# The end of the first layer of a four-layer convolution kernel: where half one's last projections land, and when they are added

### What does this kernel compute?

```python
def _L0_conv_ref(x, q_w, q_dw, kv_w, kv_dw, ln_w, ln_b, proj_w, proj_b):
    q = conv2d(conv2d(x, q_w, 0), q_dw, 1, groups=c)
    kv = conv2d(conv2d(x, kv_w, 0), kv_dw, 3, groups=2 * c)
    k, v = (kv[:, :c], kv[:, c:])
    qp = patchify(q, PATCH)          # PATCH = 8
    kp = patchify(k, PATCH)
    of = jnp.fft.fft2(qp) * jnp.fft.fft2(kp)
    out = jnp.fft.ifft2(of).real.astype(x.dtype)
    out = unpatchify(out)
    mu = out.mean(axis=1, keepdims=True)
    var = ((out - mu) ** 2).mean(axis=1, keepdims=True)
    out = (out - mu) / jnp.sqrt(var + 1e-05) * ln_w + ln_b
    out = out * v
    return conv2d(out, proj_w, 0) + proj_b
```

### Which lines change?

Half one's projections go to banks 0 and 1 for all four blocks (`proj_bank`), so blocks 2 and 3 wait for half two's variances of blocks 0 and 1. Half two's transposes share banks 2 and 3 (`zt_bank`), so those of blocks 2 and 3 wait for the copies of 0 and 1. The inverses of half two's blocks 2 and 3 no longer wait for an add. VectorE's adds of blocks 2 and 3 move from either side of `scale(1, 1)` to behind the last `scale`, and TensorE waits for the third add before it writes bank 0 again.

```diff
         def inv_bank(half, b):
             return b
+
+        def zt_bank(half, b):
+            return b if half == 0 else 2 + b % 2
+
+        def proj_bank(half, b):
+            return LB + b if half == 1 else b % 2
...
             def inverse_late(b):
 
                 pe.wait_ge(spec_ready, step_number(1, 1, 2 * (b // 2) + 1) + 1)
-                pe.wait_ge(x0_add, b + 1)
+                if b < 2:
+                    pe.wait_ge(x0_add, b + 1)
                 inverse(1, b)
...
                 else:
                     pe.wait_ge(z_pool, 2)
                     pe.wait_ge(z_dve, LB + 1 + b // 2)
+                    if b >= 2:
+                        pe.wait_ge(zv_ready, LB + b - 1)
                 for j in range(JB):
                     patch = NEO * (j % 2) + BLK * (JB // 2 * b + j // 2)
-                    last = nc.tensor.transpose(ps[:, b, j * P:(j + 1) * P],
+                    last = nc.tensor.transpose(ps[:, zt_bank(half, b), j * P:(j + 1) * P],
                                                z_n[half][:, patch:patch + BLK, :].rearrange("p n c -> p (n c)"), k("ident"))
...
             def project(half, b):
 
                 pe.wait_ge(zv_ready, LB * half + b + 1)
+                if half == 0 and b >= 2:
+                    pe.wait_ge(ln_var, LB + b - 1)
                 rows = zv[:, (LB * half + b) % ZV, :].rearrange("p (j s r x) -> p r s j x", j=JB, s=4, r=BLK)
                 for g in range(BLK):
                     for r in range(BLK):
-                        last = nc.tensor.matmul(ps[C * r:C * (r + 1), LB * half + b, g * P:(g + 1) * P], proj[:, g, :], rows[:, r],
+                        last = nc.tensor.matmul(ps[C * r:C * (r + 1), proj_bank(half, b), g * P:(g + 1) * P], proj[:, g, :], rows[:, r],
                                                 start=half == 0, stop=half == 0 or g == BLK - 1)
...
             for b in range(1, LB):
                 project(1, b)
 
+            pe.wait_ge(x0_add, 3)
             keep_warm(0, 1)
...
-                nc.scalar.activation(zv[:, n % ZV, :], ps[:, b, :], ACT.Copy).then_inc(zv_ready, 1)
+                nc.scalar.activation(zv[:, n % ZV, :], ps[:, zt_bank(half, b), :], ACT.Copy).then_inc(zv_ready, 1)
...
-                nc.vector.tensor_tensor(part, ps[:, b, :].rearrange("p (g s w) -> p g s w", g=BLK, s=HR // BLK), part, ALU.add
+                nc.vector.tensor_tensor(part, ps[:, proj_bank(0, b), :].rearrange("p (g s w) -> p g s w", g=BLK, s=HR // BLK), part, ALU.add
                                         ).then_inc(x0_add, 1)
...
             product(3 * STEPS + 2)
             product(3 * STEPS + 3)
-            add_projection(2)
             scale(1, 1)
-            add_projection(3)
             for b in range(2, LB):
                 center(1, b)
             for b in range(2, LB):
                 variance(1, b)
             for b in range(2, LB):
                 scale(1, b)
+            for b in range(2, LB):
+                add_projection(b)
             for b in range(2, LB):
                 projected_stats(b)
```

### Where does the old version spend its time?

How to read it: one execution, slowest core, us unless ns; L and a number is a source line. 1 busy time by engine, 2 the same in 40 slices (tenths; PEclk the granted TensorE clock), 3 DMA queues, 4 the chain that set the end, 5 groups by cost and what they waited for, 6 DMA issues and landing times.

```text
span 307.1 us, 10293 instructions; the slowest of 8 cores (305.5 to 307.1 us)
## 1 busy us (share of the span) xinstructions
PE 295.7 (96%) x4494; PEld 200.4 (65%) x4494; DVE 203.7 (66%) x385; ACT 146.3 (48%) x275; POOL 128.5 (42%) x171
## 2 busy tenths in 40 slices
PE   8999999999999997999999999999999999899995
PEld 3599999998799892768863433335433334478684
DVE  2650665334896589793108729966999799897565
ACT  1076168888466662585351035100885200574841
POOL 2092087477744375292001070000900465692462
PEclk9999999999999999999999999999999999999999
DMA  6999505933443019205420004700046200036633
GB/s 163 301 325 312 183 4 129 238 99 90 96 100 81 4 35 289 43 4 119 98 46 2 0 0 114 171 2 0 3 94 143 49 0 2 2 98 165 163 140 137
DMA packets 11213, 31.06 MB, mean 101 GB/s; under 512 B 1856, under 2 KB 3392, under 8 KB 10592
## 3 DMA queue, kind: packets, MB, share of 16 engines
q1 hardware_dynamic: 11120, 30.27, 36.7%
q0 software_dynamic: 48, 0.13, 0.1%
HBM read 12.92 MB, written 2.10 MB: 49 GB/s over the span
## 4 chain that ended last, share of the span: by engine, by line
PE 73%; DVE 13%; issue 6%; ACT 4%; POOL 2%; DMA 1%; SPq 1%; POOLq 0%; ACTq 0%; DVEq 0%
PE ps L781 21%; PE ps L696 10%; PE ps L796 7%; PE ps L661 6%; PE ps L577 4%; PE ps L820 4%; DVE xs L1569 3%; PE ps L640 3%; PE ps L615 2%; PE ps L712 2%; PE ps L720 2%; DVE xs L1578 2%; PE ps L914 1%; PE ps L806 1%; PE ps L749 1%
## 5 line engine op out<-in xcount | busy, mean ns | idle before, releaser
L781 PE MATMUL ps<-arena 128*32 128x512 f32 (+3 forms) x840 | 84.4, 556 | 0.3 <-DMA arena<-arena 0.2
L781 PEld LDWEIGHTS ps<-arena 128*32 128x32 f32 x840 | 32.2, 108 | 49.8 <-issue 46.9
L696 PE MATMUL ps<-arena,tv 128*64 128x64 f32 x512 | 33.1, 223 | 0.0
L696 PE MATMUL ps<-arena,tk 128*64 128x64 f32 x512 | 33.0, 223 | 0.0
L696 PEld LDWEIGHTS ps<-arena,tk 128*64 128x64 f32 x512 | 31.2, 138 | 1.3 <-issue 0.4
L696 PEld LDWEIGHTS ps<-arena,tv 128*64 128x64 f32 x512 | 31.3, 138 | 1.1 <-issue 1.1
L1072 ACT ACTIVATE arena<-ps 64x512 f32<-64x512 f32 (+1 forms) x40 | 23.5, 588 | 16.3 <-PE ps L696 15.8
L1341 DVE TENSOR_TENSOR arena<-ps,arena 64x256 f32<-64x256 f32 x32 | 13.5, 422 | 16.2 <-ACT arena L1072 15.9
L577 PE MATMUL ps<-tk 128*128 128x512 f32 (+1 forms) x42 | 22.6, 678 | 1.5 <-DVE tk L1397 1.5
L1810 POOL TENSOR_TENSOR xs<-xs,arena 128x256 f32<-128x256 f32 x16 | 13.1, 843 | 23.6 <-DVE xs L1569 23.6
L1668 POOL TENSOR_TENSOR small<-small,const 128x1 f32<-128x1 f32 x4 | 2.2, 561 | 48.7 <-DVE small L1303 48.7
(11 more groups left out here) (174 smaller groups left out, 599.3 us busy)
## 6 DMA issues: line engine op xcount, KB each, us to landing
arena<-arena SPq DMA_DIRECT2D x32, 132.0 KB, 2.4
arena<-arena SPq DMA_DIRECT2D x16, 196.0 KB, 3.1
arena<-arena SPq DMA_DIRECT2D x10, 288.0 KB, 4.8
arena<-arena SPq DMA_DIRECT2D x10, 287.0 KB, 4.6
arena<-k_toeplitz SPq DMA_DIRECT2D x1, 2048.0 KB, 17.2
tv<-v_table SPq DMA_DIRECT2D x2, 1024.0 KB, 21.2
xs<-x_rows SPq DMA_DIRECT2D x8, 256.0 KB, 3.6
arena<-arena SPq DMA_DIRECT2D x16, 119.0 KB, 2.3
```

Source lines behind the costliest of these rows:

```text
L696: last = nc.tensor.matmul(ps[NF * v:NF * (v + 1), b, c:BANK:NCH], t[:, h, ch0 + c, :], kvt[:, slot_pair(half, cc, h), odd, v, ch0 - CC * c ...
L781: last = nc.tensor.matmul(ps[C * r:C * (r + 1), n if bank is None else bank, W * q.start:W * q.stop], w[:, r, dx, :], buf[:, q0 + q.start: ...
```

### What were the times without the change?

| | |
|---|---|
| time, median of 3 runs | 308.87 us (308.6 to 309.2) |
| profiled execution: its time | 308.88 us |
| profiled execution: span of the slowest core (all cores) | 307.1 us (305.5 to 307.1) |
| busy TensorE / VectorE / ScalarE / GpSimd | 96% / 66% / 48% / 42% |
| granted TensorE clock | 0.997 to 1.0 of full speed |
| chain that ended last, by engine | TensorE 73%, VectorE 13%, issue 6%, ScalarE 4%, GpSimd 2% |

### What was predicted before the run?

TensorE is busy for 96% of the span, but VectorE was taken to set the pace at the first layer's end. The sum was 308.87 - 0.7 = 308.2 us, with a range of 307.7 to 308.8 us.

### Faster or slower?

Run time stayed within half a per cent, down by 0.26%.

| | before | after |
|---|---|---|
| time, median of 10 runs | 308.93 us | 308.08 us |
| ratio, 95% interval | | 0.9974 (0.9966 to 0.9983) |
| profiled execution: span of the slowest core (all cores) | 307.1 us (305.5 to 307.1) | 306.4 us (304.7 to 306.4) |
| last spectral product to group norm, us | 18.12 or 18.13 in seven cores, 17.57 in one | 17.30 to 17.32 in all eight |

Faster by 0.26%, which is 0.80 us (0.53 to 1.05). One execution of before, at 352.91 us, was disturbed and is not in the ratio.

What follows compares the result with a forecast made beforehand.

Steps and rivals of the forecast that it cites:

- What bounds the gain: End of first layer: bank 2's first reduction on VectorE, free at about 115.5, waits for TensorE's inverse behind the last projections.
- a term a little too small: Reduction of bank 2 in half two's layer norm: starts at about 115.9 instead of 116.64, 0.7 us earlier.
- the step that missed: TensorE's inverse (1.08 us from 114.83): loses its wait for the first add, but can hardly start earlier.
- the adds come back free: Behind the last scaling: 1.3 to 1.4 us of adds against VectorE idle times of 1.24 us and then 0.17 us.
- the shared banks' waits: Extra waits of the shared banks: met before TensorE reaches them, with 0.0 to 0.1 us allowed.
- the gain lasts to the end: After the group norm: all that follows depends on it, so the 0.7 us should last to the kernel's end.
- The rival, a scaling blocked by GpSimd: Scaling of banks 2 or 3 beside GpSimd's gating: gives 0.55 us back, time 308.7 us; chance within 0.2% was 0.39.

### Why was the prediction right?

The forecast was a gain of 0.7 us, to 308.2 us; the kernel took 308.08 us, at a ratio of 0.9974 (0.9966 to 0.9983), a gain of 0.80 us.

**The main cause** is the order in VectorE's queue. Two adds of half one's projections stood between VectorE's last spectral product and the reduction with which half two's last two blocks begin their layer norm. With the adds moved behind the last scaling, that reduction starts 2.53 us after the product instead of 3.31, and the first group norm of the second layer is done 17.31 us after it instead of 18.12. With the shared banks and the freed inverses, but the adds in their old place, that stretch was 18.07 to 18.09 us on seven cores and the time that of before (ratio 0.9997, 0.9987 to 1.0007). So the bank changes bring next to nothing themselves; they make the move possible. Without them the inverse of block 2 would wait for an add that VectorE's queue holds behind the scaling of that same block, so neither could ever start. This follows from the program; no run shows it.

**What bounds the gain: right, with a term a little too small.** VectorE got back more than the 0.8 us: two adds, each of which had held its queue for 0.61 us, and 0.55 us of a scaling that GpSimd had blocked. 0.95 us of this became a wait for TensorE's inverse, which stands behind half one's last projections, as the prediction said. It also said that this inverse could hardly start earlier without its wait for the first of the two adds. That was the step that missed: the inverse started 1.40 us after the product instead of 1.50, and it did so too with the adds left in their old place. The reduction follows the inverse's start by 1.12 us, so with the inverse in its old place it would have come 2.62 us after the product instead of 3.31: of the 0.81 us, that is 0.69 by estimate, 0.10 is the inverse's earlier start, and the remaining 0.02 lies in the distances behind the reduction. With the inverses put ahead of the last projection the reduction came another 0.57 us earlier and the stretch fell to 16.80 us (ratio 0.9959 to before), which shows that TensorE's order is the bound now.

**That the adds come back free: right.** The prediction put 1.3 to 1.4 us of adds against 1.24 us in which VectorE waited for half two's projections, and a little more in the next gap. The adds took 1.28 us. With the two adds cut to a few elements the stretch stayed at 17.31 to 17.32 us.

**That the shared banks' waits are met in time: right.** The prediction allowed them 0.0 to 0.1 us; half two's transposes kept their distance of 2.33 us.

**That the gain lasts to the end: right.** 0.81 us were gained up to the group norm, and 0.80 us (0.53 to 1.05) in the kernel's time.

**The rival, a scaling blocked by GpSimd, did not come about, and the trace of before held a part of the gain in it.** The scalings of blocks 2 and 3 took 0.69 us on all cores of the kernel after. In the kernel before, the scaling of block 1 took 1.24 us on seven of eight cores, because GpSimd's multiplications ran beside it, and 0.69 us on the eighth, where the stretch was 17.57 us. One wait on GpSimd that keeps its second multiplication back, with nothing else changed, made it 17.57 us on all cores (ratio 0.9986, 0.9977 to 0.9995). From there the change would be worth only 0.26 us. The prediction counted the 1.24 us as a fixed length and had VectorE free for the reduction some 2.2 us after the product; the scaling's length is one outcome of a race, and VectorE was free after 1.57 us. For this sum it made no difference, since a scaling of either length ends before the inverse does: with a small operation ahead of it in the kernel after, the scaling was blocked again on three cores (1.25 us), and there too the reduction started 2.52 or 2.53 us after the product and the stretch was 17.31 or 17.32 us. That was luck: with the inverse 0.56 us earlier, where the reduction came 1.95 us after the product, a scaling blocked like that would have ended 0.2 us too late (an estimate from these two runs). The two gains therefore don't add up: lifting the block alone gives 0.55 us, and moving the adds gives all 0.81 with the block or without it.

The block lasts until the other engine's operation is done. Wherever in the layer norm GpSimd held up a scaling, or a scaling one of GpSimd's multiplications, the one held up grew by the overlap of the two in the records, less 0.13 to 0.15 us. VectorE's scaling grew by 0.06 us for an overlap of 0.20, by 0.55 for 0.69 and by 1.08 for 1.22; GpSimd's multiplication grew from 0.69 to between 1.13 and 1.25. The Trainium skill, page "SBUF — State Buffer", section "SBUF: two separate sides", states this as a rule: a port pair of SBUF is held for the whole instruction by whichever of the two engines starts first, when the VectorE operation has two SBUF inputs and GpSimd's reads SBUF, and the other blocks. The trace agrees that the other waits for the end; the adds, with one input from PSUM, took 0.68 to 0.69 us beside GpSimd too.

### What carries over to other kernels?

Before an operation is taken out of an engine's queue, ask what the next one in that queue will wait for instead: here 1.77 us came free and 0.81 us was gained, because the inverse on TensorE was the next bound. Work that only the end of a stage needs belongs where its engine already waits; renaming PSUM banks is what may allow that, and is worth next to nothing without the move (some 0.04 us of the stretch here). An operation that takes longer than usual beside GpSimd can be a loss of its own, which a single wait may lift; what that is worth depends on the next bound: 0.55 us in the kernel before, nothing in the kernel after.

### What was not expected of the hardware?

Which engine goes first differs between cores of one execution, and hundredths of a microsecond seem to settle it. In the kernel before, the scaling and GpSimd's second multiplication start within 0.02 us of each other in the records; GpSimd won on seven cores, at 114.89 against 114.87 on the slowest, and VectorE on one, where both read 114.83; on another core both read 114.55, and GpSimd won. In the kernel after, VectorE's scaling meets GpSimd's first multiplication instead and starts 0.01 to 0.05 us ahead of it (114.68 against 114.73 on the slowest core); VectorE wins on all eight cores, and it is GpSimd whose operation takes 1.19 to 1.22 us, off the path. A recorded lead of 0.02 us thus lost in the kernel before and won in the kernel after: the recorded starts do not tell the winner when they lie this close; the durations do.
